# Expert results through DRAM: rows written per expert, fetched per token, instead of a weighted sum on TensorE

**Profile.** One profiled execution on the slowest core, in us unless ns is written; L12 is line 12 of the kernel. 1 busy time (PEld: TensorE's weight loads), 2 busy tenths in 40 slices (PEclk: granted clock), 3 DMA queues, 4 the chain that ended last, 5 costly groups with the idle time before them and its releaser, 6 DMA issues.

```text
span 505.2 us, 6346 instructions
## 1 busy us (share of the span) xinstructions
PE 459.5 (91%) x2294; PEld 365.9 (72%) x2294; DVE 409.2 (81%) x691; ACT 281.7 (56%) x303; POOL 78.7 (16%) x96
## 2 busy tenths in 40 slices
PE   4989779999999998996999989886799999999894
PEld 2745648888888787675899978565488888887773
DVE  8989883888989874865999787875779999977782
ACT  3164444777777664522444355445287787858742
POOL 5421000000000000237676100200000000000000
PEclk9999978999999999997999999979599999999998
DMA  8912643888887737786567144053659888863801
GB/s 289 289 56 60 232 141 149 305 318 306 311 329 284 276 124 320 233 296 190 164 200 255 60 166 167 0 190 122 227 207 341 317 317 328 313 262 136 317 8 43
DMA packets 23348, 109.21 MB, mean 216 GB/s; under 512 B 6204, under 2 KB 6876, under 8 KB 12432
## 3 DMA queue, kind: packets, MB, share of 16 engines
q1 hardware_dynamic: 18112, 93.86, 51.2%
q0 software_dynamic: 4912, 14.84, 9.2%
q10 hardware_dynamic: 288, 0.03, 0.1%
HBM read 106.43 MB, written 2.29 MB: 215 GB/s over the span
## 4 chain that ended last, share of the span: by engine, by line
PE 70%; DVE 16%; DMA 5%; ACT 4%; issue 2%; POOL 1%; DVEq 0%; ACTq 0%; SPq 0%; POOLq 0%
PE bank L1400 14%; PE bank L1401 13%; PE bank L1405 13%; PE bank L1779 3%; PE bank L1781 3%; DVE wlo L851 3%; PE bank L1395 3%; PE bank L1656 2%; PE bank L1393 2%; PE bank L1394 2%; PE bank L1596 2%; DMA node_rows<-A_sb 2%; PE bank L1530 1%; PE bank L1605 1%; DMA raw<-in_weights_dram 1%
## 5 line engine op out<-in xcount | busy, mean ns | idle before, releaser
L851 DVE TENSOR_TENSOR wlo<-raw,whi 128x2048 fp32r<-128x2048 f32 x73 | 165.4, 2287 | 17.6 <-ACT whi L611 16.3
L611 ACT ACTIVATE whi<-raw 128x2048 fp32r<-128x2048 f32 x73 | 137.3, 1911 | 8.2 <-PE bank L1748 8.2
L1400 PE MATMUL bank<-whi,xe_hi 128*128 128x512 f32 x192 | 79.3, 413 | 1.4 <-ACT xe_hi L640 1.4
L1401 PE MATMUL bank<-wlo,xe_hi 128*128 128x512 f32 x192 | 77.4, 403 | 0.0
L1405 PE MATMUL bank<-whi,xe_lo 128*128 128x512 f32 x192 | 52.7, 396 | 0.0
L1400 PE MATMUL bank<-whi,hT_hi 128*128 128x512 f32 (+1 forms) x124 | 46.8, 384 | 1.4 <-ACT hT_hi L663 1.4
L1401 PE MATMUL bank<-wlo,hT_hi 128*128 128x512 f32 (+1 forms) x124 | 45.5, 373 | 0.0
L1400 PEld LDWEIGHTS bank<-whi,xe_hi 128*128 128x128 f32 x192 | 37.3, 194 | 9.9 <-ACT xe_hi L640 1.8
L1401 PEld LDWEIGHTS bank<-wlo,xe_hi 128*128 128x128 f32 x192 | 37.4, 195 | 7.9
L1405 PEld LDWEIGHTS bank<-whi,xe_lo 128*128 128x128 f32 x192 | 36.7, 191 | 8.8
L591 POOL DMA_INDIRECT gath<-node_rows,src_i x34 | 38.8, 1140 | 23.5 <-DVE mp L1318 9.7
(11 more groups left out here) (293 smaller groups left out, 888.9 us busy)
## 6 DMA issues: line engine op xcount, KB each, us to landing
raw<-in_weights_dram SPq DMA_DIRECT2D x85, 1024.0 KB, 5.7
ea<-in_ea_dram SPq DMA_DIRECT2D x8, 256.0 KB
node_rows<-xn POOLq DMA_DIRECT2D x4, 256.0 KB, 2.5
gath<-node_rows,src_i POOLq DMA_INDIRECT x34
x<-in_x_dram SPq DMA_DIRECT2D x1, 512.0 KB, 3.9
gw<-in_L_ffn_gw_dram SPq DMA_DIRECT2D x1, 512.0 KB, 9.2
node_rows<-A_sb POOLq DMA_DIRECT2D x2, 256.0 KB, 7.8
out_dram<-x SPq DMA_DIRECT2D x2, 256.0 KB, 2.7
```

The costliest lines, as they stand in the source:

```text
L611: act.activation(whi[n % SPL][:, :, :], raw[n % RAW][:, :, :], ACT.Copy).then_inc(hi_cut, 1)
L851: dve.tensor_tensor(wlo[n % SPL][:, :, :], raw[n % RAW][:, :, :], whi[n % SPL][:, :, :].bitcast(f32), ALU.subtract).then_inc(lo_cut, 1)
L1400: pe.matmul(ps, xh[:, blocks + k, :], whi[w % SPL][:, k, cs], start=first and k == 0, stop=False)
L1401: pe.matmul(ps, xh[:, blocks + k, :], wlo[w % SPL][:, k, cs], start=False, stop=False)
```

**Old kernel.**

- median of 3 runs: 510.08 us (508.14 to 513.75)
- the profiled execution: 507.03 us, span 505.2 us
- granted TensorE clock, mean: 0.96 of full
- TensorE busy: 459.5 us, 91%
- VectorE busy: 409.2 us, 81%
- ScalarE busy: 281.7 us, 56%
- GpSimd busy: 78.7 us, 16%
- DMA moved: 109.21 MB, mean 216 GB/s
- chain that ended last: PE 70%, DVE 16%, DMA 5%, ACT 4%
- store of 256 KB of rows by GpSimd (`node_rows<-xn`), issue to landing: 2.5 us

**Task.**

```python
# first layer: two of eight experts per token, GELU experts (512 -> 1024 -> 512)
gate_weights = softmax(relu(xf @ gw1 + gb1) @ gw2 + gb2)
top_w, top_idx = top_k(gate_weights, 2)
top_w = softmax(top_w)
combine = zeros((T, E)).at[arange(T)[:, None], top_idx].add(top_w)
for e in range(E):
    h = gelu(xf @ we1[e] + be1[e])
    y = h @ we2[e] + be2[e]
    out = out + combine[:, e:e + 1] * y
# second layer: the same routing by the top two of eight; each expert is one LSTM step from a zero
# state, so that only three of the four gates count
gates = xt @ Wi + b
h = sigmoid(o_) * tanh(sigmoid(i_) * tanh(g_))
y = h @ Wo + bo
```

**Patch.** The results of the eight main experts no longer pass TensorE a second time. ScalarE copies each result from bank 7 to `y_sb`, and GpSimd writes it as 128 rows of `y_rows` in DRAM. VectorE works out for each token and each of its two choices which row holds the result (`token_rows`); a choice that did not fit into the 128 slots points to a row of zeros. Behind the last expert GpSimd fetches four tiles of rows by indirect DMA, and VectorE multiplies them by the token's weights and adds them to x (`token_sums`). Further jobs keep the old way. The weights of the main experts leave the turned columns (`TURN` falls from 24 to 8), and `turn_g` remains for experts 2 to 7 and further jobs. The output bias is split into a high, a low and a repeated high row set, stored in DRAM ahead of time, and multiplied by the weights in one pass of 24 rows (`comb3`), now behind the eighth expert; its reload between the layers goes. The expert weights, the list of further jobs and the turning of `comb3` move from ahead of the first step to steps 1 to 3.

```diff
 GNN_B = (LSTM_B[1], LSTM_B[1] + 2 * 3 * C // P)
-BIAS = GNN_B[1]
+OUT_B = (GNN_B[1], GNN_B[1] + 2 * E * C // P)
+BIAS = OUT_B[1]
+ZERO_ROW = E * P
+OUT_ROW = E * P + 1
+Y_ROWS = OUT_ROW + 4 * E
 SPL = 4
 WJ = E + MORE
-TURN = 2 + 2 * WJ
+TURN = 2 + 2 * MORE
 HOT0 = 16
...
         x_out = sem("x_out")
+        y_out = [sem(f"y_out{i}") for i in range(2)]
+        y_in = sem("y_in")
+        sum_ok = sem("sum_ok")
         last_ps, last_hi, last_lo, tile_ps = (sem(n) for n in ("last_ps", "last_hi", "last_lo", "tile_ps"))
...
+            def load_out(layer):
+                for i, half in enumerate((0, 0, 1)):
+                    at = OUT_ROW + E * (2 * half + layer)
+                    pool.dma_start(b_out[E * i:E * i + E, :].bitcast(f32), y_rows[at:at + E, :]).then_inc(bias_in, 16)
+
...
             keep_bias(2 + 2 * SCRATCH, GNN_B, 2)
-            pool.wait_ge(rows_out, 16 * 6)
+            for half, part in enumerate((b_hi, b_lo)):
+                kept = y_rows[OUT_ROW + 2 * E * half:OUT_ROW + 2 * E * (half + 1), :].rearrange("r d -> (r d)")\
+                    .rearrange("(i p k) -> p i k", i=2, p=P)
+                pool.dma_start(kept, part[:, OUT_B[0]:OUT_B[1]].bitcast(f32)
+                               .rearrange("p (i k) -> p i k", i=2)).then_inc(rows_out, 16)
+            pool.wait_ge(rows_out, 16 * 8)
             for row, tile in enumerate((g2s, g2b)):
                 pool.dma_start(tile[:, :], node_rows[row, :].partition_broadcast(P)).then_inc(bias_in, 16)
-            pool.wait_ge(gate["zero"], 2)
+            pool.wait_ge(gate["par"], PAR_ALL)
             load_bias(b_rows, 2, FFN_B, 0, LOW, E)
-            pool.dma_start(b_out[:, :], A["L0_ffn_be2"]).then_inc(bias_in, 16)
+            pool.dma_start(y_rows[ZERO_ROW:ZERO_ROW + 1, :], gb_rows[P - 1:P, 0:D].bitcast(f32)).then_inc(bias_in, 16)
+            load_out(0)
             load_bias(gb_rows, 2 + 2 * SCRATCH, GNN_B, 0, 2, 2)
...
+            def keep_y(run, e):
+                pool.wait_ge(run.y_cut, e + 1)
+                pool.dma_start(y_rows[e * P:(e + 1) * P, :], y_sb[:, e % 2, :]).then_inc(y_out[e % 2], 16)
+
             def gathers(run):
-                pool.wait_ge(rows_out, 16 * (6 + NT) if run.layer == 0 else 16 * (8 + 2 * NT))
+                pool.wait_ge(rows_out, 16 * (8 + NT) if run.layer == 0 else 16 * (10 + 2 * NT))
                 for e in range(2, E):
-                    pool.wait_ge(idx_ok, (E - 2) * run.layer + e - 1)
+                    pool.wait_ge(*run.slot_read(e))
                     if e >= 4:
...
                         .then_inc(xg_in[e % 2], 16)
+                    if e >= 4:
+                        keep_y(run, e - 4)
+                for e in range(E - 4, E):
+                    keep_y(run, e)
+                pool.wait_ge(idx_ok, (E - 1) * (run.layer + 1))
+                for i in range(2):
+                    pool.wait_ge(y_out[i], 16 * (E // 2) * (run.layer + 1))
+                for n in range(NT):
+                    for k in range(2):
+                        pool.indirect_dma_start(
+                            out=y_tok[:, n, k, :], out_offset=None, in_=y_rows[:, :],
+                            in_offset=bass.IndirectOffsetOnAxis(ap=row_i[:, n, k:k + 1], axis=0)).then_inc(y_in, 16)
...
             keep_bias(2, LSTM_B, 1)
-            pool.wait_ge(rows_out, 16 * (8 + NT))
+            pool.wait_ge(rows_out, 16 * (10 + NT))
             load_bias(b_rows, 2, LSTM_B, 0, LOW, E)
-            pool.dma_start(b_out[:, :], A["L1_ffn_bo"]).then_inc(bias_in, 16)
             pool.wait_ge(bias_in, ROWS[1])
...
                     act.wait_ge(*run.used(run.last_out(e)))
-                    act.wait_ge(run.gt_sb, e + 1)
+                    if e < E:
+                        if e >= 2 or run.layer:
+                            act.wait_ge(y_out[e % 2], 16 * (E // 2 * run.layer + e // 2))
+                        act.activation(y_sb[:, e % 2, :], B[7][:, :], ACT.Copy).then_inc(run.y_cut, 1)
+                        return
+                    act.wait_ge(run.gt_sb, e - E + 1)
                     act.activation(y_hi[:, :], B[7][:, :], ACT.Copy,
...
                 def last_outputs(e):
-                    act.wait_ge(run.gt_sb, e + 1)
+                    act.wait_ge(run.gt_sb, e - E + 1)
                     for h, cs in enumerate(HALVES):
...
                 xe_two()
-                act.wait_ge(gate["d"], run.layer + 1)
-                act.activation(tw[:, :, 1], tw[:, :, 0], ACT.Exp).then_inc(gate["dexp"], 1)
                 for step in range(E):
...
                         turned(step - 1)
+                    if step == 1:
+                        act.wait_ge(gate["d"], run.layer + 1)
+                        act.activation(tw[:, :, 1], tw[:, :, 0], ACT.Exp).then_inc(gate["dexp"], 1)
                     if step >= 2:
...
                         more_cuts(run.end, run.last_out(E - 2) + SPL + 1)
-                        outputs(E - 1)
-                    else:
-                        last_outputs(E - 1)
+                    outputs(E - 1)
...
+            def choice_weights():
+                dve.wait_ge(gate["exp"], 1)
+                link(dve.tensor_reduce(red2[:, :], pr[:, :, 0:E], AX, ALU.add))
+                link(dve.reciprocal(red[:, :], red2[:, :]))
+                link(dve.tensor_scalar(tw[:, :, 1], pr[:, :, E], 1.0, None, ALU.subtract))
+                dve.tensor_tensor(tw[:, :, 0], tw[:, :, 1], red[:, :], ALU.mult).then_inc(gate["d"], 1)
+
             def expert_weights(nth):
-                if nth == 1:
-                    dve.wait_ge(gate["exp"], 1)
-                    link(dve.tensor_reduce(red2[:, :], pr[:, :, 0:E], AX, ALU.add))
-                    link(dve.reciprocal(red[:, :], red2[:, :]))
-                    link(dve.tensor_scalar(tw[:, :, 1], pr[:, :, E], 1.0, None, ALU.subtract))
-                    dve.tensor_tensor(tw[:, :, 0], tw[:, :, 1], red[:, :], ALU.mult).then_inc(gate["d"], 1)
                 dve.wait_ge(gate["dexp"], nth)
...
                 link(dve.tensor_tensor(tw[:, :, 3], tw[:, :, 1], tw[:, :, 2], ALU.mult))
-                link(dve.tensor_tensor(oh[:, :, :, :], oh[:, :, :, :],
+                link(dve.tensor_tensor(ohw[:, :, :, :], oh[:, :, :, :],
                                        tw[:, :, 2:4].unsqueeze(3).to_broadcast([P, NT, 2, E]), ALU.mult))
-                link(dve.tensor_tensor(comb[:, :, :], oh[:, :, 0, :], oh[:, :, 1, :], ALU.add))
-                link(dve.tensor_copy(turner[:, :, 2:2 + E], comb[:, :, :]))
-                dve.tensor_tensor(turner[:, :, 2 + WJ:2 + WJ + E], comb[:, :, :],
-                                  turner[:, :, 2:2 + E].bitcast(f32), ALU.subtract).then_inc(gate["turner"], 1)
+                link(dve.tensor_tensor(comb[:, :, :], ohw[:, :, 0, :], ohw[:, :, 1, :], ALU.add))
+                for i in (0, 2):
+                    ins = dve.tensor_copy(comb3[:, :, i, :], comb[:, :, :])
+                link(ins)
+                dve.tensor_tensor(comb3[:, :, 1, :], comb[:, :, :],
+                                  comb3[:, :, 0, :].bitcast(f32), ALU.subtract).then_inc(gate["comb3"], 1)
+
+            def token_rows():
+                dve.tensor_tensor(row_at[:, :, :], posm[:, :, :],
+                                  epos[:, :].unsqueeze(1).to_broadcast([P, NT, E]), ALU.add)
+                link(dve.tensor_scalar(penal[:, :, :], posm[:, :, :], float(P), float(2 * Y_ROWS), ALU.is_ge, ALU.mult))
+                link(dve.tensor_tensor(row_at[:, :, :], row_at[:, :, :], penal[:, :, :], ALU.add))
+                link(dve.tensor_tensor(row_of[:, :, :, :], oh[:, :, :, :],
+                                       row_at[:, :, :].unsqueeze(2).to_broadcast([P, NT, 2, E]), ALU.mult))
+                link(dve.tensor_reduce(row_f[:, :, :], row_of[:, :, :, :], AX, ALU.add))
+                dve.tensor_scalar(row_i[:, :, :], row_f[:, :, :], float(ZERO_ROW), None, ALU.min)\
+                   .then_inc(idx_ok, 1)
...
                 def slots(e):
-                    dve.wait_ge(run.turn_ps, max(3, e + 1))
+                    dve.wait_ge(run.turn_ps, e - 1)
                     at = SLOTS * (e % 4)
-                    if 2 <= e < E:
+                    if e < E:
                         dve.tensor_scalar(idx[:, e:e + 1], B[5][:, at:at + 1], -1.0, 0.0, ALU.add, ALU.max)\
                            .then_inc(idx_ok, 1)
+                        return
                     dve.tensor_copy(tid[:, e:e + 1], B[5][:, at:at + 1])
-                    dve.tensor_reduce(wslot[:, e:e + 1], B[5][:, at + 2 + e:at + TURN:WJ], AX, ALU.add)\
+                    dve.tensor_reduce(wslot[:, e:e + 1], B[5][:, at + 2 + e - E:at + TURN:MORE], AX, ALU.add)\
                        .then_inc(run.slots, 1)
...
                 def turned_g(e):
-                    dve.wait_ge(run.slots, e + 1)
+                    dve.wait_ge(run.slots, e - E + 1)
                     dve.tensor_scalar(GT[:, e % 3, :], iota_t[:, :], tid[:, e:e + 1], -1.0,
```

(146 more changed lines are left out.)

9 lines of the change are left out of this document (4 added, 5 removed).

**After the run.** The kernel now needs 4.4% less time.

The changed kernel took 492.12 us (median of 4 runs, 485.24 to 498.42) against 510.9 us of the kernel before beside it; the ratio is 0.9556, with a 95% interval of 0.9419 to 0.9692. The ratio takes the undisturbed runs alone, so it is not that of the two medians. A second set of runs of the same kernel narrowed it: 492.41 against 509.23 us, ratio 0.9651, interval 0.9600 to 0.9702. So the change takes off about 18 us; forecast were 25.

What follows compares the result with a forecast made beforehand. The prediction took TensorE to set the pace in both expert layers, with weight DMA the next limit. Its terms, 11 + 16 + 2 - 3 - 1 = 25 us off 510, gave 485 us, range 475 to 497.

Steps and rivals of the forecast that it cites:

- The sums: Both expert layers: removing sixteen weighted sums of main experts from TensorE frees 15 us, of which 11 us remain.
- saturated DMA: Expert weight loads: bytes per us grow by an eighth, and near full DMA share about 4 us are lost again.
- The stop in the first step: Each layer's first step: moving routing work later and the bias to the end saves 16 us in all.
- about 10 us a layer: Each layer's first step: what could go; counted as 8, since VectorE must still do the work beside its cuts.
- the wait for turned weights and the bias matmuls: First steps: what lies in the stop, 10.4 us of waiting on VectorE over both layers and 7.5 us of matmuls.
- The reload of the output bias: Between the layers: 5.2 us on the chain, of which about 2 us come free.
- The fetch: Row fetch after the experts: issue, write and landing 12 us; 3 us charged in the first layer, with one further job.
- The second layer's fetch is hidden: End of second layer: the extra jobs behind the eight experts hide the row fetch.
- The strongest way to end slower: DMA saturates, sums give nothing, fetch holds first layer's end 15 us or more, VectorE's cuts delayed; slower 0.05.
- 516 us: Whole kernel: about the time predicted if the strongest way to end slower came true.

**Why the prediction was right, and where its terms were off.**

The forecast was 485 us, 475 to 497, and 25 us less; measured are 492.12 and, in a second set, 492.41 us, some 18 us less. The kernel became faster for two causes of about the same size. With only the TensorE time of the sixteen weighted sums put back into the changed kernel it took 501.76 us, 9.4 us more. With only the first step of each layer put back to the old order, with its wait, it took 503.39 us, 11.0 us more. Against these 20 us stand some 4 us for the fetch of the rows: without it the kernel took 488.32 us. These differences need not add up to the 18 us to the last us, since each is uncertain by 3 to 4 us. The terms that count were right in place and sign; the gains were all taken somewhat too high, which is why the sum is too.

**The sums: forecast 11 us, measured 9.4.** The forecast set 4 of 15 us aside for a saturated DMA. The rise in traffic came: in two experts' time of the first layer the rate went from 315 to 359 GB/s and the DMA share from 0.84 to 0.95. But TensorE did not wait for it. From 110 to 163 us the trace after has one wait of TensorE, for a weight cut:

```profile
PE bank L1486 <- DVE wlo L912: 0.2, 1, 0.2
```

An expert takes 13.24 us from result to result there, before it took 14.07. What held the rest back lay in the second layer: the sums' time put back showed in full in the first layer (7.3 us from the first to the eighth result, for some 7 us put in), and with only 4.0 us in the second, where VectorE sets the pace of the second to fourth steps. The chain of waits of the changed kernel there (start us, us, what) is VectorE from 355.65 to 387.7 us, cut behind cut, with the moved routing among it and a register load of 1 us:

```profile
361.06 2.20 DVE wlo L912
363.26 0.60 DVE hT_lo L1216
363.86 4.40 DVE wlo L912 x2
...
374.45 0.18 DVE more_i L1140
...
374.65 0.97 DVEq L1290
...
376.45 2.20 DVE wlo L912
```

**The stop in the first step: forecast 16 us, measured 11.0.** The place was right. In the traces of the kernel before and of the changed one the first step, from the last copy of gathered tokens to the first result, shrank from 31.13 to 21.40 us and from 37.17 to 27.05 us, the forecast "about 10 us a layer". A part of that is the clock. In the kernel before TensorE was busy for 0.5 us from 66 to 70 us, its granted clock was 0.50 (1.2 GHz) from 70 to 75 us, and the bias matmuls, the turning of the activations and eight matmuls of the next product ran at that rate; in the changed kernel it was 1.00 from 59.6 to 81 us. By estimate from the lines below, from 1.09 us for the same turning after and from 0.23 us for a matmul at the full clock, that is some 4 us of the first layer's step.

```profile
69.61 3.78 PE bank L1530 x4
73.39 1.90 PE bank L1656 x8
75.29 0.43 PE bank L1400
```

Two things were under-rated. The routing work costs more where it went: from the first to the eighth result the kernel with the old first step took 88.53 and 85.54 us, the changed one 89.77 and 87.94 in its first trace, so 1.2 and 2.4 us are given back. And the gain is not the same in each execution: in a second trace the changed kernel ran at half rate for a part of the first step (granted clock 0.81 from 58 to 75 us) and took 23.16 and 28.77 us, 1.8 and 1.7 us more. Beside this second trace the kernel with the old first step loses 8.6 and 6.6 us in the first steps (31.74 and 35.41 us) and wins back 2.2 and 2.0 us up to the eighth results, 11.0 us in sum, as measured. The two traced executions as wholes differ by 5.9 us only, as the stretch between the layers, which the edit does not touch, took 133.8 us in the one and 139.9 in the other.

What made the stop was also named only in part. The forecast saw the wait for turned weights and the bias matmuls. With the old order and the fp32 bias alone put back, the kernel took 499.03 us, 6.6 us more, and TensorE waited for the turned weights for 1.9 and 2.1 us. The other 4.4 us came when VectorE also had to read the turned columns first; the waits were then 2.8 and 6.3 us, before the change 3.5 and 6.9. TensorE turned these columns behind its first product, VectorE made the list of further jobs only then, and TensorE waited for the weights that came behind that list: each engine in turn stood in the other's way.

**The reload of the output bias: forecast 2 us, measured next to none.** It was on the chain, but the load of the other bias rows, issued just ahead of it, ends a wait of the same length. GpSimd's wait at that place (first the kernel before, then the changed one) only changed its name:

```profile
POOL mp L579 <- DMA b_out<-in_L_ffn_bo_dram: 5.0, 1, 5.0
```

```profile
POOL mp L635 <- DMA b_rows<-node_rows: 5.0, 1, 5.0
```

**The fetch: forecast 3 us, measured about 4, and 7.3 at the end of the first layer.** The term that was mis-sized is the landing. The forecast gave 12 us to write, issue and landing together; they took 18.5 us, of which 9.05 us are the landing. The cause is the graph step's weights, whose loads go out in the same time: with these loads held until the rows were there, the rows came 4.8 us after the last issue instead of 9.1, and the first layer ended 3.6 us earlier. The Trainium skill, page "DMA: Bandwidth & Descriptors", section "Queues, rings and completion order", says that a DMA engine takes turns between the queues that have work for it, a packet at a time; that would slow the rows and not park them behind all the weights. The traces agree that the loads slow the fetch (9.1 against 4.8 us); which of the two ways it is, they do not tell.

Not all of the 7.3 us is a wait for the rows. In the changed kernel's first trace ScalarE's last copy of the further job's result comes 16.54 us after the eighth result, before 14.55, and the first addition of a bank's sums into x another 6.94 us later, before 1.65: so 2.0 us come from TensorE and 5.3 from the stretch in which VectorE waits for the rows and adds them. Without the fetch the stretch from the eighth result to that addition still took 20.04 us, before the change 16.2. In it TensorE stood still for 3.0 us ahead of the further job's turned activations, behind a jump in the program, and some fifteen of the 256-column matmuls behind it ran at about 0.21 us in place of 0.12; in the changed kernel's first trace they ran at 0.12. The gap, 2.7 to 3.0 us long, stands in all four traces with the changed kernel's TensorE program (the changed kernel twice, without the fetch, with the loads held) and in none of the kernels whose TensorE program differs (the one before, and those with the sums' time or the old first step put back). So it goes with the program. In all four a packet of 16 KB of the instruction queue starts within 0.3 us of the gap's start, and TensorE goes on 1.5 to 1.7 us after the packet's end; but such a packet stands at that place in the other kernels too, where TensorE does not stop. What makes the gap stays open.

**The second layer's fetch is hidden, as forecast.** Two further jobs follow its eighth expert; from the eighth result to the end it took 38.5 us before, 41.6 and 37.9 us in the two traces after.

**The strongest way to end slower** did not come. DMA rose to a share of 0.95 with TensorE waiting 0.2 us, and the end of the first layer lost 7.3 us, not 15. The forecast did not add up its 516 us for that case: with nothing from the sums, 15 us lost at the end and its other terms as they stand, it would be 508; the delay of VectorE's cuts has no price in it.

**What to carry to other kernels.**

Where two engines wait for each other in a stage's first step, undo the parts one by one: here the order of the work and a full fp32 bias gave 6.6 us and one wait between the engines another 4.4. A transfer taken off the critical path pays only if no other of the same length ends beside it; look at what ran in parallel before counting it. A round trip through DRAM at a stage's end competes with the next stage's weight loads, and one wait that held these loads until the rows had landed brought the rows 4.3 us earlier at no visible cost.

**What the hardware showed that was not expected.**

The indirect loads of 128 rows of 2 KB landed 9.1 us after the last issue beside the graph step's 1 MB weight loads and 4.8 us after it with these loads held. Loading a number into a register of VectorE stood for 0.97 us on the chain (374.65 us), in the middle of a stretch that VectorE bounds. And TensorE's rate behind the routing varied between two executions of the same program: the first product of the first layer's first expert ran at 0.23 us a matmul of 512 columns in the one and at 0.43 us, at a granted clock of 0.50 (1.2 GHz), for its first eight in the other, both times behind gathers of which most ran at half rate; the first step took 21.40 us in the one and 23.16 in the other.
